# Three rows of indirect DMAs on GpSimd, issued one at a time

**Profiler page.** How to read it: one execution, slowest core, us unless ns; L and a number is a source line. 1 busy time by engine, 2 the same in 40 slices (tenths; PEclk the granted TensorE clock), 3 DMA queues, 4 the chain that set the end, 5 groups by cost and what they waited for, 6 DMA issues and landing times.

```text
span 3265.8 us, 43345 instructions
## 1 busy us (share of the span) xinstructions
PE 2978.8 (91%) x16713; PEld 1966.9 (60%) x16713; DVE 1833.2 (56%) x3296; ACT 1068.1 (33%) x1341; POOL 1852.6 (57%) x1677
## 2 busy tenths in 40 slices
PE   5899987699999999999999999997997899989888
PEld 4556656589988998544444444447866565334366
DVE  6857766565224334544444343317655346988877
ACT  0122340231112113222222222226635435666644
POOL 2788877777677200277767777501266403766643
PEclk8899998899999999999999999998998999999999
DMA  8545648544235324454545444415479868788832
GB/s 294 128 88 126 143 157 307 187 147 148 93 118 167 115 105 148 142 174 152 173 155 172 137 152 140 157 59 234 171 276 386 323 228 319 276 294 283 294 110 92
DMA packets 278225, 601.66 MB, mean 184 GB/s; under 512 B 87818, under 2 KB 111391, under 8 KB 276640
## 3 DMA queue, kind: packets, MB, share of 16 engines
q1 hardware_dynamic: 97002, 277.17, 23.8%
q0 software_dynamic: 93280, 139.07, 15.5%
q10 hardware_dynamic: 87736, 182.65, 15.4%
HBM read 431.69 MB, written 186.42 MB: 189 GB/s over the span
## 4 chain that ended last, share of the span: by engine, by line
PE 50%; DVE 15%; DMA 13%; POOL 11%; issue 8%; ACT 3%; SPq 1%; DVEq 0%; ACTq 0%; POOLq 0%
PE ps L416 32%; DMA EM<-ee,adr 4%; POOL EM L2348 4%; POOL gr L2358 4%; DVE yp L1729 4%; POOL gl L2358 3%; DMA yg<-YD,recs_i 3%; PE ps L421 2%; PE ps L686 2%; PE ps L687 2%; PE ps L688 2%; DMA vv<-VD 1%; PE ps L475 1%; DVE eqj L907 1%; PE ps L477 1%
## 5 line engine op out<-in xcount | busy, mean ns | idle before, releaser
L686 PE MATMUL ps<-sl,x 128*128 128x512 f16 (+1 forms) x1280 | 487.9, 381 | 19.1 <-ACT ue L2081 14.7
L687 PE MATMUL ps<-sl,x 128*128 128x512 f16 (+1 forms) x1280 | 487.5, 381 | 0.0
L688 PE MATMUL ps<-sl,x 128*128 128x512 f16 (+1 forms) x1280 | 487.4, 381 | 0.0
L416 PE MATMUL ps<-wb,xh 128*128 128x256 f16 (+1 forms) x2560 | 427.6, 274 | 8.4 <-DVE xl L1221 5.5
L2402 POOL DMA_INDIRECT yg<-YD,recs_i x204 | 268.1, 1314 | 266.4 <-DMA YD<-yo 150.7
L2358 POOL DMA_INDIRECT gl<-XL,ei x167 | 178.5, 1069 | 314.4 <-DMA XR<-xrn 263.7
L416 PE MATMUL ps<-wb,xl 128*128 128x256 f16 (+1 forms) x1280 | 350.1, 274 | 0.0
L2300 POOL DMA_INDIRECT T<-cnt,adr x167 | 280.9, 1682 | 93.0 <-issue 40.1
L1536 DVE TENSOR_TENSOR gl<-gl,gr 128x768 f32<-128x768 f32 (+1 forms) x56 | 53.4, 953 | 409.0 <-DMA gr<-XR,ei 409.0
L416 PEld LDWEIGHTS ps<-wb,xh 128*128 128x128 f16 (+1 forms) x2560 | 254.9, 101 | 37.8 <-DVE xl L1221 6.7
L1729 DVE SCALAR_TENSOR_TENSOR yp<-yg,recs_i,yp 128x1024 f16<-128x1024 f32 x204 | 251.6, 1279 | 32.7 <-ACT yp L2208 32.2
(11 more groups left out here) (376 smaller groups left out, 6198.0 us busy)
## 6 DMA issues: line engine op xcount, KB each, us to landing
UD<-ue ACTq DMA_DIRECT2D x144, 256.0 KB, 2.8
uu<-UD SPq DMA_DIRECT2D x72, 512.0 KB, 6.9
YD<-yo ACTq DMA_DIRECT2D x72, 512.0 KB
rf<-in_L_gnn_weight ACTq DMA_DIRECT2D x128, 256.0 KB, 2.9
sw<-in_L_gnn_weight SPq DMA_DIRECT2D x128, 256.0 KB, 3.5
EM<-neg ACTq DMA_DIRECT2D x40, 625.0 KB
eb<-EM SPq DMA_DIRECT2D x9, 2500.0 KB, 9.6
slab<-T SPq DMA_DIRECT2D x27, 625.0 KB, 6.4
```

Source lines behind the costliest of these rows:

```text
L416: i = pe.matmul(ap, l, r, start=(q == 0), stop=(q == len(pairs) - 1))
L686: pe.matmul(ps[0:r, :], high, t[:, 0, :], start=(k == 0), stop=False)
L687: pe.matmul(ps[0:r, :], high, t[:, 1, :], start=False, stop=False)
L688: i = pe.matmul(ps[0:r, :], low, t[:, 0, :], start=False, stop=(k == 7))
```

**Starting point.**

| | us |
|---|---|
| median of 3 runs | 3269.02 (3268.28 to 3272.38) |
| the profiled execution, its own time | 3267.54 |
| its span | 3265.8 |
| TensorE busy | 2978.8 (91%) |
| GpSimd busy | 1852.6 (57%) |
| VectorE busy | 1833.2 (56%) |
| ScalarE busy | 1068.1 (33%) |

**Task.**

```python
edge_index = jnp.stack([src, dst])
x = _layernorm(x + gcn(x, edge_index, W, b))
x = _layernorm(x + sage2(x, src, dst, W_self0, W_neigh0, b0, W_self1, W_neigh1, b1))
x = _layernorm(x + gat(x, edge_index, rms_w, W_down, Wl, Wr, att, W_up))
x = _layernorm(x + rgcn_gate(x, edge_index, edge_type_8, weight, root, bias, w_gate, b_gate))
# rgcn_gate: for r in range(8):
#     mask = edge_type == r
#     sums = segment_sum(x[src] * mask, dst); cnt = segment_sum(mask, dst)
#     out += (sums / max(cnt, 1)) @ weight[r]
```

**Modification.** In each of the three rows, transfer t waits on GpSimd until transfer t-1 of the same row has landed. Data, addresses and order stay as they are.

```diff
             def share(t):
+                if t >= 1:
+                    w.wait_ge(*ct_in("ct", t - 1))
                 pool.indirect_dma_start(
                     out=cnt[:, 1, t:t + 1], ...,
-                    in_offset=...).then_inc(*ct_in.tick("ct"))
+                    in_offset=...).then_inc(*ct_in.tick("ct", t))
+                ct_in.at["ct",] = ct_in.n

             def put_record(t):
+                if t >= 1:
+                    w.wait_ge(*pt_put("last", t - 1))
                 pool.indirect_dma_start(
                     out=PT, ..., in_=rec_i[:, t, :],
-                    ...).then_inc(*pt_put.tick("last"))
+                    ...).then_inc(*pt_put.tick("last", t))
+                pt_put.at["last",] = pt_put.n

             def times(t):
                 w.wait_ge(*bd_out("bd"))
+                if t >= 1:
+                    w.wait_ge(*cg_in("cg", t - 1))
                 pool.indirect_dma_start(
                     out=cg[:, t:t + 1], ...,
-                    in_offset=...).then_inc(*cg_in.tick("cg"))
+                    in_offset=...).then_inc(*cg_in.tick("cg", t))
+                cg_in.at["cg",] = cg_in.n
```

More of the change, by code:

```diff
@@ L2316, in share @@
             def share(t):
+                if t >= 1:
+                    w.wait_ge(*ct_in("ct", t - 1))
                 pool.indirect_dma_start(
                     out=cnt[:, 1, t:t + 1], out_offset=None, in_=CT.rearrange("a b -> (a b)").rearrange("(c d) -> c d", d=1),
-                    in_offset=bass.IndirectOffsetOnAxis(ap=adr[:, 1, t:t + 1], axis=0)).then_inc(*ct_in.tick("ct"))
+                    in_offset=bass.IndirectOffsetOnAxis(ap=adr[:, 1, t:t + 1], axis=0)).then_inc(*ct_in.tick("ct", t))
+                ct_in.at["ct",] = ct_in.n
             def put_record(t):
+                if t >= 1:
+                    w.wait_ge(*pt_put("last", t - 1))
                 pool.indirect_dma_start(
                     out=PT, out_offset=bass.IndirectOffsetOnAxis(ap=place[:, t:t + 1], axis=0), in_=rec_i[:, t, :],
-                    in_offset=None, bounds_check=NPAD - 1, oob_is_err=True).then_inc(*pt_put.tick("last"))
+                    in_offset=None, bounds_check=NPAD - 1, oob_is_err=True).then_inc(*pt_put.tick("last", t))
+                pt_put.at["last",] = pt_put.n
             def times(t):
                 w.wait_ge(*bd_out("bd"))
+                if t >= 1:
+                    w.wait_ge(*cg_in("cg", t - 1))
                 pool.indirect_dma_start(
                     out=cg[:, t:t + 1], out_offset=None, in_=BD.rearrange("a b -> (a b)").rearrange("(c d) -> c d", d=1),
-                    in_offset=bass.IndirectOffsetOnAxis(ap=adr[:, 0, t:t + 1], axis=0)).then_inc(*cg_in.tick("cg"))
+                    in_offset=bass.IndirectOffsetOnAxis(ap=adr[:, 0, t:t + 1], axis=0)).then_inc(*cg_in.tick("cg", t))
+                cg_in.at["cg",] = cg_in.n
             w.wait_ge(*ct_out("ct"))
```

**Effect.** Run time went up by 19.7%.

The kernel after takes 3911.74 us in the median of ten runs (3900.07 to 3931.21), against 3269.71 us (3258.38 to 3278.51) for the kernel before beside it. The ratio is 1.1967, 95% interval 1.1943 to 1.199: 642 us slower. The profiled execution took 3920.09 us, its span is 3918.3 us, so 652.5 us above the span before.

What follows compares the result with a forecast made beforehand. TensorE was taken to set the pace where the change acts; last record near 397 + 1553 = 1950 us, 1950 - 1325 = 625, less some 15, so 3269 + 610 = about 3880 us, range 3680 to 4130.

Steps and rivals of the forecast that it cites:

- The main cause: GpSimd's three rows: issue plus landing replaces the overlapping period, 1553 us in all, last record landing near 1950 us.
- The mean of 3.1 us per transfer: All three GpSimd rows: 3.1 us taken as mean issue plus landing, estimated from the logit scatters; 2.7 gives 3680, 3.6 gives 4130.
- The slack: GpSimd idles 263.7 us before its first gather; ScalarE is ready at about 1325 us, and 625 us beyond lies on the path.
- What stands behind the rows: ScalarE's first slab and SyncE's read wait for the last record; XL and XR stores, gathers and the attention stage move too.
- VectorE's hold-up, "some 50 us" for TensorE, at no further cost: VectorE stops before writing records until the first row lands near 915 instead of 860 us, delaying TensorE some 50 us inside the larger wait.
- The 15 us given back: After the late last record: some 15 us taken off the 625 us for slabs and VectorE work ready early.
- The other side: Strongest way to end not slower: rows hidden with a period under 1.85 us, time 3269 us; chance within 0.2% 0.01.

**Why the prediction was right.**

The time was forecast at 3880 us with a range of 3680 to 4130, and it came at 3911.7 us. The steps that carry the sum held, in part because unequal rows averaged out; two side terms were mis-sized. Point by point:

**The main cause.** The prediction made of each overlapping row a chain of issue and landing. Each of the 501 small transfers now does cost its whole landing, because GpSimd waits for it: 3.42 us in the row that reads CT, 3.18 in the row that reads BD and 2.91 in the row of records into PT, in place of 1.33 to 1.38 us. The rows run from 399.9 us to a last landing near 1982.7 us, while ScalarE was ready for what stands behind them at 1324.4 us before. Its first slab started 658.3 us later, and the span grew by 652.5 us. That the landing is paid, and not the waiting as such, was shown on the chip: with two transfers under way, and as good as the same number of waits, the kernel took 3306.2 us, 29 above the kernel before. A wait whose transfer had already landed left GpSimd idle for 0.30 to 0.33 us in the median, against 0.30 to 0.31 with no wait.

**The mean of 3.1 us per transfer.** It was taken from another row of the same kind, whose landing took 2.1 to 5.4 us, 2.8 in the median. Measured over all three rows: (1982.7 - 399.9) / 501 = 3.16 us. By the spans the forecast was 42 us low (610 against 652.5): 30 from this difference, 3 from the later start of the rows, and 9 from a term treated below. The medians differ by 642 us, which is 10 less than the spans do, and so the forecast of the time is 32 us low. But one mean for three rows was right only on balance, and that is luck: the prediction did not reckon with the traffic. Beside the traffic of the early layers a transfer takes 3.3 to 3.9 us, in the quiet stretches that the change itself makes 2.6 (a gather of 4 bytes per edge) to 2.9 (a scatter of 16). With 25 MB of extra stores put beside the rows, and nothing else changed, the kernel took 3978.3 us, and a transfer in their first stretch 3.93 us in place of 3.34. So traffic is a cause; whether it is the only one of the whole spread was not shown.

The Trainium skill, "DMA: Bandwidth & Descriptors", section "Anatomy of one DMA — SWDGE (gpsimd) path", puts the fixed cost of a transfer at about 2.0 us, most of it the receipt of the write. The shortest landings here, 2.1 to 2.2 us, agree with it, while beside traffic single landings took up to 10.0 us. The same page of the Trainium skill, section "Latency and other measured facts", says that a lighter load on the memory makes the fixed cost smaller. The 2.6 to 3.9 us above go that way.

**The slack.** The prediction took 1325 us as the point up to which a late record costs nothing, and put all beyond it on the path. Shown: with the BD row alone one at a time, the kernel took 3354.8 us, 77 above its kernel before, as ScalarE's slab moved by 88.8 us; the row itself became 333 us longer (from 223 to 556) and the kernel paid only what passed the slack.

**What stands behind the rows.** The prediction named ScalarE's slab, SyncE's read of the records and, by ScalarE's order, the stores that GpSimd's gathers need. ScalarE did wait 571.6 us, and SyncE's read moved from 1324.3 to 1983.1 us; what SyncE's wait alone would cost was not tried. But it was not all: VectorE's wait for the BD row, and the gathers' place behind all three rows on GpSimd, are missing from it. They cost nothing in this change, where the records come last. With the records put ahead of the BD row ScalarE was free 417 us earlier and the time stayed at 1.197 times the kernel before: VectorE then waited 416.4 us for BD, and the gathers came only behind that row.

**VectorE's hold-up, "some 50 us" for TensorE, at no further cost.** VectorE has to wait for the CT row before it writes the records; the prediction had that row land near 915 us. That it costs nothing more was right, the size was not. The CT row runs beside the heaviest traffic and took until some 969 us, so VectorE stood for 111.7 us and ScalarE was ready some 87 us later (1411.1 in place of 1324.4 us). It cost nothing more: with the CT row overlapping again the kernel took 3652.1 us and the slab came 266.9 us earlier, no more than the last record did. With that row alone one at a time, the two delays ran side by side and the kernel lost 83 us, not their sum.

**The 15 us given back.** The prediction took off some 15 us for slabs and VectorE work that would be ready early. Mis-sized: 5.8 us. The 658.3 us at ScalarE's slab are 655.2 at the first gather (2001.6 against 1346.4 us), 654.2 at the last logit scatter and 652.5 at the end. The lower mean clock of TensorE (0.883 against 0.962 granted) is no cause. The granted clock was 0.50, the lower of its two levels (1.2 GHz), from 1497 to 1983 us, where TensorE did nothing, and its busy time grew by 9 us in all, from 2978.8 to 2987.7 us. The Trainium skill, "TensorE: Matmul & The Clock Gate", section "What's actually happening", has an idle array at 1.2 GHz by default. This trace agrees, with 0.50 granted through the hole.

**The other side.** By the prediction the slack could have hidden the rows only with a period under 1.85 us. No transfer that was waited for landed in under 2.1 us; the period came near that, or under it, only with two under way: 1.79 to 2.07 us beside traffic and 1.44 us in the quiet.

**What to carry to other kernels.**

Where the small transfers of a row do not depend on one another, keep at least two under way: here one at a time cost 642 us, and two, with two semaphores in turn, cost 29. To price a serial row, take issue plus landing from a row that already waits, in a stretch with the same traffic, and set its end against the moment at which the first engine behind it is ready. Look for every engine that waits for the row and for what follows it on its own engine, since opening one lock can leave the next one shut.

**What the runs showed of the hardware.**

- A 128-element indirect transfer that is waited for takes 2.56 us (4-byte gather) or 2.91 us (16-byte scatter) from start to start with the DMA engines 1% busy, and the gather 3.31 us at 37% and 3.9 us at 57%; the scatter takes 3.75 us at 39%. For the gather from CT the median landing goes from 2.2 us at 1% to 2.9 us at 57%, and single landings reach 10.0 us.
- Two under way nearly halve that within the same traffic: gathers 2.07 us at 57% and 1.79 us at 38%, scatters 1.98 us at 36% and 1.44 us at 2%.
- A wait whose transfer has already landed adds next to nothing: 0.30 to 0.33 us idle in the median between two issues with it, 0.30 to 0.31 without.
- The 4-byte gather lands later than the scatter at the least (2.2 against 2.1 us), yet in the quiet its period is the shorter, 2.56 to 2.66 against 2.91 us. Why was not tried.
